# The squares of the keys move from VectorE to ScalarE, and the last head pair is normalised before the next stage

**Profile.** How to read it: one execution, slowest core, us unless ns; L and a number is a source line. 1 busy time by engine, 2 the same in 40 slices (tenths; PEclk the granted TensorE clock), 3 DMA queues, 4 the chain that set the end, 5 groups by cost and what they waited for, 6 DMA issues and landing times.

```text
span 618.1 us, 8744 instructions; the slowest of 8 cores (608.8 to 618.1 us)
## 1 busy us (share of the span) xinstructions
PE 470.8 (76%) x2855; PEld 235.0 (38%) x2855; DVE 254.8 (41%) x645; ACT 227.4 (37%) x728; POOL 26.7 (4%) x54
## 2 busy tenths in 40 slices
PE   0589999998787776777669377596698558889984
PEld 0234444444444435566324133242343234333331
DVE  3000034445666663423204152453637771455553
ACT  0123310004556664333516174354546302233233
POOL 2020000000000000000201010011000000000000
PEclk9999999999999997876778698787979978999998
DMA  7659542007000006271399685855908100122222
GB/s 98 116 99 160 102 85 51 1 1 137 1 2 1 2 2 102 45 126 29 63 154 164 114 144 88 145 94 104 171 17 188 37 1 1 43 94 102 103 102 102
DMA packets 10428, 49.26 MB, mean 80 GB/s; under 512 B 1917, under 2 KB 3072, under 8 KB 7889
## 3 DMA queue, kind: packets, MB, share of 16 engines
q0 software_dynamic: 6864, 38.12, 36.8%
q1 hardware_dynamic: 3522, 10.60, 4.5%
HBM read 77.38 MB, written 9.45 MB: 140 GB/s over the span
## 4 chain that ended last, share of the span: by engine, by line
PE 46%; DMA 23%; DVE 12%; ACT 11%; issue 6%; POOL 1%; DVEq 0%; ACTq 0%; POOLq 0%
DMA scr<-wuaug 13%; PE pb L320 8%; PE pb L279 6%; PE pb L459 6%; PE pb L1035 5%; PE pb L354 4%; DMA xstg<-xtok 4%; DMA axA<-xT 4%; ACT scr L390 3%; ACT scr L395 2%; PE pb L581 2%; PE pb L551 2%; DMA wg<-wk 2%; PE pb L413 1%; DVE scr L533 1%
## 5 line engine op out<-in xcount | busy, mean ns | idle before, releaser
L390 ACT ACTIVATE scr<-pb,mxb 128x64 bf16<-128x64 f32 x128 | 42.1, 329 | 94.8 <-DVE mxb L385 94.8
L459 PE MATMUL pb<-wg,scr 128*65 128x512 bf16 x112 | 41.7, 535 | 44.7 <-DMA scr<-wuaug 37.8
L279 PE MATMUL pb<-axA,wg 128*128 128x512 bf16 x224 | 55.5, 389 | 24.5 <-DMA axA<-xT 23.4
L711 PE MATMUL pb<-wg,axD 128*128 128x512 bf16 x256 | 61.6, 384 | 5.8 <-DVE iostg L728 5.2
L1035 PE MATMUL pb<-wg,axC 128*128 128x512 bf16 x240 | 56.7, 378 | 8.1 <-ACT iostg L1077 8.1
L354 PE MATMUL pb<-axA,wg 128*128 128x512 bf16 x224 | 53.6, 379 | 1.1 <-DVE axC L327 1.1
L320 PE MATMUL pb<-wg,axA 128*128 128x512 bf16 x224 | 53.6, 379 | 0.0
L664 ACT ACTIVATE axD<-pb,ddbuf 128x64 bf16<-128x64 f32 x128 | 46.2, 369 | 13.6 <-DVE ddbuf L653 13.1
L670 ACT ACTIVATE axD<-pb,ddbuf 128x64 bf16<-128x64 f32 x128 | 46.8, 376 | 0.0
L284 ACT ACTIVATE axD<-pb,smallsb 128x512 bf16<-128x512 f32 x32 | 22.0, 687 | 58.8 <-PE pb L276 58.8
L395 ACT ACTIVATE scr<-pb,mxb 128x64 bf16<-128x64 f32 x128 | 42.7, 334 | 0.0
(11 more groups left out here) (169 smaller groups left out, 726.1 us busy)
## 6 DMA issues: line engine op xcount, KB each, us to landing
wg<-wct POOLq DMA_DIRECT2D x8, 2048.0 KB, 16.5
out<-iostg SPq DMA_DIRECT2D x16, 512.0 KB, 2.6
axA<-xT POOLq DMA_DIRECT2D x4, 1024.0 KB, 13.3
wg<-wk POOLq DMA_DIRECT2D x2, 1024.0 KB, 10.8
wg<-wv POOLq DMA_DIRECT2D x1, 2048.0 KB, 27.9
wg<-wq POOLq DMA_DIRECT2D x1, 2048.0 KB, 14.8
wg<-wo POOLq DMA_DIRECT2D x1, 2048.0 KB, 15.8
xstg<-xtok POOLq DMA_DIRECT2D x8, 256.0 KB, 11.3
```

The source lines that it names most:

```text
L279: st=(kc == 0): t.matmul(o, a, b, start=st, stop=False))
L390: sc.activation(o, i_, AF.Exp, bias=b, scale=1.0))
L459: st=(kc == 0): t.matmul(o, a, b, start=st, stop=False))
L711: st=(kc == 0): t.matmul(o, a, b, start=st, stop=False))
```

**Old kernel.**

| | before |
|---|---|
| time, median of 2 runs (lowest to highest) | 624.41 us (619.12 to 629.71) |
| the profiled execution: its time, the span of its slowest core | 619.75 us, 618.1 us |
| spans of the 8 cores | 608.8 to 618.1 us |
| TensorE busy | 470.8 us (76%) |
| VectorE busy | 254.8 us (41%) |
| ScalarE busy | 227.4 us (37%) |
| chain that ended last: TensorE, DMA, VectorE, ScalarE | 46%, 23%, 12%, 11% |
| DMA from HBM, read and written | 77.38 MB, 9.45 MB |

**Computes.**

```python
logits = einsum('bhld,hdf->bhlf', k, W0) - 0.5 * sum(k * k, axis=-1, keepdims=True)
alpha  = softmax(logits over (token, feature))           # one softmax per head
N      = einsum('bhlf,bhld->bhfd', alpha, v)
D      = sum(alpha, axis=2)                              # over tokens
phi    = softmax(einsum('bhld,hdf->bhlf', q, W0))
out    = einsum('bhlf,bhfd->bhld', phi, N) / (einsum('bhlf,bhf->bhl', phi, D) + 1e-6)
x      = layernorm(x + out @ Wo.T + bo)
# feed-forward: the product M_e = up_W[e] @ conv_W[e] is made for all 8 adapters e,
# and the chosen one is used after the statistics are known
```

**Patch.** The four squares of a pair become ScalarE activations with the function Square, on ScalarE's list at the place where they stood on VectorE's. The products wait for ScalarE's semaphore instead of VectorE's. The line that holds VectorE back until the products of the pair before are done stays, on VectorE. In the second part, the reciprocal, the broadcast and the scalings of the last pair, which stood between the second and third group of the first token tile of the next stage, move up to the end of the key stage.

```diff
@@ key stage
             for lb in range(4):
                 src2 = axD[:, c * 2048 + lb * 512: c * 2048 + lb * 512 + 512]
                 dstk = scr[:, SCR_K2 + lb * 512: SCR_K2 + lb * 512 + 512]
-                k2lb[(c, lb)] = emi("vector", lambda v, o=dstk, a=src2:
-                                    v.tensor_mul(o, a, a), "ve")
+                k2lb[(c, lb)] = emi("scalar", lambda sc, o=dstk, a=src2:
+                                    sc.activation(o, a, AF.Square, bias=0.0,
+                                                  scale=1.0), "sc")
...
-                wait("tensor", "ve", k2lb[(c, lb)])
+                wait("tensor", "sc", k2lb[(c, lb)])
...
         p4_dcol(C - 1)
         p4_zpair(C - 1)
+        p4_recip(C - 1)
+        p4_bc(C - 1)
+        p4_ndb_evac(C - 1)
+        ve_nd_all = cnt["ve"]
+        dbg_out("ndb", ndb[:], [("ve", ve_nd_all)])
@@ next stage
-        def p5_A(lt, gset=None):
+        def p5_A(lt):
             for g, (c0, c1) in enumerate(AGRP):
-                if gset is not None and g not in gset:
-                    continue
...
         for s in range(LT + 4):
-            if s == 0:
-                p5_A(0, gset=(0, 1))
-                p4_recip(C - 1)
-                p4_bc(C - 1)
-                p4_ndb_evac(C - 1)
-                dbg_out("ndb", ndb[:], [("ve", cnt["ve"])])
-                p5_A(0, gset=(2,))
-            elif s < LT:
+            if s < LT:
                 p5_A(s)
```

**Forecast.** The prediction took a ring of waits in the key stage, no engine full, as the bound: 7.2 us from five borders, less 2.4, plus about 0.4, net 5.2 us, so 619.8 becomes about 614.5 us, range 608 to 621 us.

**Effect.** The kernel now needs 2.0% less time.

| | before | after |
|---|---|---|
| median of all runs, side by side (lowest to highest) | 621.96 us (619.12 to 661.98), 10 runs | 608.36 us (607.05 to 631.3), 11 runs |
| ratio to before, 95% interval | 1 | 0.9796 (0.9772 to 0.9819) |
| profiled execution: its time, slowest core's span | 619.75 us, 618.1 us | 610.16 us, 608.5 us |
| spans of the 8 cores, their mean | 608.8 to 618.1, 613.8 us | 595.3 to 608.5, 603.3 us |

The account below looks back on a forecast made before the run.

Parts of the forecast that it names:

- The size of the ring: Key stage, five borders between pairs: taking the four squares out lets TensorE go on 1.43 us sooner each, 7.2 us.
- The scalings stay in the ring: Key stage: the scalings, from 277.6 to 278.8 us, still hold TensorE, so its wait shrinks but does not go away.
- Room on ScalarE: Pair of 8.0 us: ScalarE is busy 2.39 us; four squares add an estimated 2.4 us and fit beside the values product.
- The loss behind the adapter product: Border behind pair 3: squares wait behind two adapter copies, the next exponential behind four squares; a loss of 2.4 us.
- 0.4 us at the start of the stage: Start of the key stage: a gain of about 0.4 us was claimed.
- The stage's gain passes through: After the key stage: everything shifts along whole; a 25.53 us load wait hides the last pair's scalings, 1 to 1.5 us.
- The clock: Later pairs of the key stage: if they keep the high granted clock instead of 0.58, the time is about 609 us.
- The sum of 5.2 us: Whole kernel: the net gain forecast from the key stage, taking 619.8 us to about 614.5 us.
- The slower side: Early pairs and adapter product: denser work brings the low clock there, some 8 us are lost, about 622 us.

**Why the prediction was right in its direction and short by more than half.**

The kernel became 2.0% faster (ratio 0.9796, 0.9772 to 0.9819). The main cause is that the squares of a pair of heads no longer stand on VectorE behind the scalings of an earlier pair. That was a ring of waits: TensorE's broadcast let VectorE scale, only then did VectorE square the keys of the next pair, and TensorE, which needs the squares, stood still for up to 1.8 us in each of five of the eight pairs. With the squares out of that ring a pair at the same granted clock went from 7.00 to 5.53 us, and with the shorter pauses the three late ones of these pairs ran at a clock of 1.00 on nearly every core, where they had run at 0.62 to 0.66 as a mean. The two together took the key stage from 66.8 to 56.0 us as a mean of the cores. With one wait that puts the ring back, and the squares still on ScalarE, the kernel took 626.58 us and was slower than before (1.0054, 1.0004 to 1.0103).

- **The size of the ring: right.** I said that taking out 1.43 us of squares lets TensorE go on 1.43 us sooner in five pairs, 7.2 us in all. At a clock of 1.00 the pair became 1.47 us shorter, and five of them went from 35.0 to 27.8 us: 7.2 us.
- **The scalings stay in the ring: right.** They still hold TensorE for 1.0 us a pair (4.9 us in five waits).
- **Room on ScalarE: right.** A square took about 620 ns, and four back to back 2.17 us, where I had taken the 597 ns of an exponential. ScalarE was busy 4.24 us of 5.54.
- **The loss behind the adapter product: right, a little smaller.** Between the fourth and fifth pair stands a group of products for the feed-forward part. I said 2.4 us, because the squares now stand behind two copies of its result on ScalarE. From broadcast to broadcast that pair went from 8.82 to 10.74 us: 1.9 us (2.1 us as a mean of the cores, on one of which the clock was low there). With the squares on VectorE instead, ahead of the scalings, the key stage was 54.1 us, and these 1.9 us were back.
- **0.4 us at the start of the stage: neither shown nor refuted.** Up to the first broadcast the stage took 10.3 us before and 9.9 us after as a mean of the cores, but single cores lay between 9.9 and 10.5 us before and between 9.6 and 10.4 us after.
- **The stage's gain passes through, and the moved scalings of the last pair cost nothing: right.** What follows the stage took 313.5 and 312.8 us, and with the squares moved alone the ratio was 0.9792 (0.974 to 0.9845).
- **The clock: the step that failed.** The sum of 5.2 us took the low clock of the late pairs as given, as if it came with the stretch of the kernel. I held only about 609 us, as a side case, for the clock rising, and gave the likeliest case 614.5 us; the measured 608.36 us is the side case. It lies 0.4 us inside the lower end of the range of 608 to 621 us, and that is owed to the width of the range and not to the sum. The profile could only hint at it: the same pair ran in 7.00 us with the clock at 1.00 and in 8.39 us at 0.55, and in both TensorE stood still in the middle. When only these pauses were filled, with 16 products a pair that nobody reads, the kernel took 614.83 us, a ratio of 0.9869 (0.9833 to 0.9904), pairs took 7.0 us at 1.00, and the key stage became 6.4 us shorter. In the five pairs the low clock cost 6.7 us before and 1.8 us after, because early pairs on several cores stayed slow: the missing term is 4.9 us. With it the stage comes out: 7.2 for the ring, 4.9 for the clock, less 2.1 behind the adapter product, and 0.3 and 0.5 us at the start and the end of the stage make 10.8 us, as measured.
- **The slower side, about 622 us, by a low clock spreading to the early pairs: the wrong sign, and a premise of one core.** The rows were of core 5, whose fourth pair ran at 1.00; on six of the eight cores both early pairs already ran at 0.53 to 0.78 before the change. Shorter pauses raised the clock; over the key stage it went from 0.75 to 0.92 on the slowest cores.

The Trainium skill, "TensorE: Matmul & The Clock Gate", Part 1, says that TensorE's clock is held at half rate by default and that activity releases it. That activity raises it the runs bear out; that half rate is the default no run here shows. The same list of products ran at either level, 1.00 or 0.55 as the mean of a pair (1.00 is 2.4 GHz, and a mean between the levels of 2.4 and 1.2 GHz is a mixture of both), and with work put into the pauses 38 of 40 such pairs ran at 0.99 or more, where 2 had.

The Trainium skill, "ScalarE: Activation LUTs", "Rules for kernel authors", says that products and sums belong on VectorE, since it is faster per element. For the single operation the trace agrees: a square took 419 ns on VectorE and about 620 ns on ScalarE. For the kernel it did not decide: 609.44 us with the squares on VectorE at an earlier place in its list, 608.36 us with them on ScalarE.

**What to carry to other kernels.**

Where an engine stands still once per iteration, look in the lists of the others for work that is ready but stands behind something that waits; an earlier place in the same list can do as much as another engine. When a change removes pauses of TensorE, ask for the granted clock of the stretch before: if it lies under 1.00 while the same work elsewhere runs at 1.00, the pauses can cost twice, and the rise of the clock is a term of the sum and not a side case. Ask it on every core: the slowest one was here one of two whose fourth pair ran at 1.00. Nor does all of it have to come back: of 6.7 us 1.8 us stayed. And when work moves to another engine, see what stands ahead of it there: here two copies took back 1.9 us.

**What was unexpected in the hardware.**

Adding 80 products to TensorE (16 in each of five pairs, 1.07 us a pair at the high clock) made the kernel 1.3% faster (0.9869, 0.9833 to 0.9904). Pauses of up to 1.8 us in a pair went with a mean granted clock of 0.53 to 0.79 in 38 of 40 pairs, and with 1.00 in the two others. With the squares moved and pauses of at most 1.0 us, 28 of 40 ran at 0.99 or more, and three, on cores 1, 3 and 7, at 0.50 or 0.51. So the length of the pause alone does not decide the clock in these runs, and what else does was not settled.
